# Two PSUM banks for the values and a written-out order in the local blocks of a hybrid transformer kernel

## The chip, the cores and the metric

One Trainium2 chip, all 8 of its cores. Core c works on batch c mod 4; the two cores of a batch do the same work up to the last attention, where each takes half of the queries. Nothing is exchanged. The metric is the device time in microseconds (us) of the slowest core. TensorE (PE), VectorE (DVE), ScalarE (ACT), GpSimd (POOL) and SyncE (SP, which issues DMAs) each run their own program in order and meet at semaphores.

## What is computed

`x` is 4 x 512 x 128. Four attention and four feed-forward layers are added to it in turn. Two of the eight are the same "local block" `_L0_ffn_ref` with the same weights, itself 6 layers deep; they are what the change touches and where most of the time goes. Cut to what matters:

```python
for i in range(6):
    x = attn_layer(shift_tokens(x), Wqkv[i], q_scale[i], k_scale[i], Wo[i]) + x
    x = ffn_layer(shift_tokens(x), ln_g[i], ln_b[i], W1[i], b1[i], W2[i], b2[i]) + x

def attn_layer(x, ...):                       # 16 heads of 64, window 32
    q, k, v = split(x @ Wqkv)                 # 128 -> 3 * 1024
    q, k = rotate(l2norm(q) * qs), rotate(l2norm(k) * ksc)
    sim = 8 * q @ k.T                         # each window sees itself and the one before
    return softmax(where(mask, -max, sim)) @ v @ Wo
def ffn_layer(x, ...):                        # 128 -> 2 * 341 -> 128
    a, gate = split((layernorm(x) * g + b) @ W1 + b1)
    return a * gelu(gate) @ W2 + b2
```

## The kernel before

`build` makes the stages one after another; `local_block` is made twice. `weave` runs the stages of an engine in a row, each a Python generator that yields after a step, and lets the first steps of the next stage join the host's steps near its end.

Inside `local_block` the work is cut into 24 **tiles** of 128 tokens (4 tiles a layer, 6 layers). A tile n has two **slabs** m = 2n and 2n + 1 of 8 heads each. `project(m)` makes queries and keys of a slab (two 128x512 fp32 products, L482) in two banks, PJ. ScalarE squares them (`square`, L654), VectorE multiplies them with the rotation tables (`rotate_straight`, L810, and `rotate_crossed`, L818, which ends the use of PJ) and sums the squares (L824); GpSimd adds the halves (L416) and scales the rows with the inverse norms (L427) that ScalarE made with Ln (L672) and Exp (L676). `turn_queries` (L488) and `turn_keys` (L502) transpose a slab on TensorE; ScalarE copies the queries (L666), VectorE the keys (L829). `score` (L521) adds to a band mask that ScalarE wrote into the bank (`set_band`, L690); VectorE takes the row maxima (L793); ScalarE makes the exponentials (`exponentials`, 8 instructions, L683); then sums, reciprocals, `normalise` on GpSimd (L435) and `turn_weights` on VectorE (L839). `values(v)` (L532) makes the values of one window of 32 tokens, four to a tile, already multiplied with the output weights; ScalarE copies them (`keep_values`, L662). `weigh_values` (L548) sums weights times values. Then the feed-forward (FF) part of the tile: `turn_out` (L556), `centre` (L562), `variance` (L566), ScalarE's norm (L700, L704, L708), `gate` (L575), `value` (L582), `gelu` (L723) between two loads of ScalarE's function tables (L760, L762), `gated` on VectorE (L856), `project_out` (L588), and `add_ff` (L862), which ends the tile. `project(2n)` of the next layer waits for `add_ff(n - 4)`.

The banks: PJ is 0 and 1, turned queries (TQ) 2, turned keys (TK) 3, which FF_VALUE, the output of `value`, shares; scores (SB) 4, values (VP) 5, PO 6, FF rows (FB) 7. With one bank for the values, `values(v)` waits for the copy of v - 1.

The order is the same on every engine program: a loop over 29 **rounds** of two steps. In round r each operation works on tile r - lag, with a lag of 0 to 4 written by hand, and `tile(r, lag)` gives none where there is no such tile:

```python
ROUNDS = TILES + 5
PJ, TQ, TK, SB, VP, PO, FB = ps[:, 0:2, :], ps[:, 2, :], ps[:, 3, :], ps[:, 4, :], ps[:, 5, :], ps[:, 6, :], ps[:, 7, :]
for r in range(ROUNDS):
    if (n := tile(r, 4)) is not None:
        project_out(n)
```

So rounds 0 to 4 and 24 to 28 hold only part of the operations, in the places that they have in a full round. No values are made in round 0, and `project_out(n)` stands at the head of round n + 4.

## Time and profile before

| | us |
|---|---|
| median of 3 runs (lowest, highest) | 1160.02 (1159.53, 1160.22) |
| the profiled execution, its own time | 1161.47 |
| its span, slowest core (1) | 1159.7 |
| busy TensorE / ScalarE / VectorE / GpSimd | 1049.1 / 892.5 / 862.8 / 604.8 |
| spans of the 8 cores | 1148.5 to 1159.7 |
| granted TensorE clock, mean, by core | 0.947 to 0.958 |

The span is the time from the first to the last instruction of the slowest core; the run's own time is 1.8 us more. A busy time is the union of an engine's instructions. TensorE's instructions overlap: where several of one kind follow each other, the time from the start of one group to the start of the next is what it costs, and this is shorter than the duration shown.

### The profile page before, as it was taken

What the parts mean: (1) busy time and instruction counts of PE and PEld (TensorE: products, weight loads), DVE (VectorE), ACT (ScalarE), POOL (GpSimd) and SP (SyncE); (2) the same over time, 40 slices, a digit from 0 to 9 for tenths busy, and PEclk for the clock granted to TensorE, in tenths of its full rate; (3) what the DMA queues carried; (4) which work ended last, traced back from release to release, by engine and by line L of the source; (5) the groups of instructions that cost most, each with busy time, mean ns of one, the idle gap of its engine ahead of it and who ended that gap; (6) DMA issues with size and microseconds to landing.
All of it is one profiled execution on the core that took longest, in us unless ns stands there. A gap on an engine that the chain in (4) does not pass through costs nothing. (4 is left out here: it accounts for less than half of the span.)

```text
span 1159.7 us, 35256 instructions; the slowest of 8 cores (1148.5 to 1159.7 us)
## 1 busy us (share of the span) xinstructions
PE 1049.1 (90%) x14466; PEld 624.5 (54%) x14466; DVE 862.8 (74%) x1486; ACT 892.5 (77%) x2234; POOL 604.8 (52%) x504
## 2 busy tenths in 40 slices
PE   6797699999999999996795999999999999968697
PEld 2531256666666556664452466666666665644254
DVE  5572488989989898973654789899998989844372
ACT  4575379999999889994282699999999998964354
POOL 3020387767677867651021776777777776620020
PEclk9999799999999999996796999999999999978798
DMA  6932202011112100000322011111102000000020
GB/s 179 265 148 91 91 3 75 20 39 38 57 38 64 39 20 3 3 3 1 89 93 91 2 39 39 57 38 57 39 21 75 24 11 3 3 19 21 1 60 6
DMA packets 28528, 56.97 MB, mean 49 GB/s; under 512 B 4188, under 2 KB 20554, under 8 KB 24528
## 3 DMA queue, kind: packets, MB, share of 16 engines
q1 hardware_dynamic: 27336, 47.83, 13.4%
q10 hardware_dynamic: 1032, 6.88, 1.6%
q8 instruction: 115, 1.88, 0.7%
q14 instruction: 45, 0.37, 0.1%
HBM read 46.00 MB, written 8.59 MB: 47 GB/s over the span
## 5 line engine op out<-in xcount | busy, mean ns | idle before, releaser
L416 POOL TENSOR_TENSOR ra<-ra,rb 128x1024 f32<-128x1024 f32 x96 | 226.7, 2362 | 52.2 <-DVE rb L818 52.2
L532 PE MATMUL ps<-wvo,z 128*32 128x512 f32 x1536 | 204.7, 604 | 1.4 <-ACT vs L662 1.4
L482 PE MATMUL ps<-wq,z 128*128 128x512 f32 x384 | 190.6, 620 | 13.0 <-DVE rb L818 8.6
L427 POOL TENSOR_TENSOR qkr<-ra,inv 128x1024 f32<-128x1024 f32 x96 | 182.6, 1903 | 6.7
L683 ACT ACTIVATE pr<-ps,neg 128x64 f32<-128x64 f32 x768 | 167.2, 333 | 3.2 <-DVE neg L793 0.2
L662 ACT ACTIVATE vs<-ps 128x512 f32<-128x512 f32 x192 | 116.6, 607 | 18.9 <-PE ps L532 18.4
L824 DVE TENSOR_REDUCE ssq<-sq 128x16 f32<-128x1024 f32 x96 | 116.5, 1214 | 19.7 <-ACT sq L654 19.6
L435 POOL TENSOR_TENSOR pn<-pr,rden 128x512 f32<-128x512 f32 x96 | 100.1, 1043 | 47.9 <-DVE rden L799 47.7
L810 DVE TENSOR_TENSOR ra<-ps,rope 128x1024 f32<-128x1024 f32 x96 | 116.6, 1215 | 8.4 <-ACT sq L654 8.4
L548 PEld LDWEIGHTS ps<-vs,pt 128*32 128x32 f32 x2976 | 87.4, 110 | 56.6 <-issue 53.7
L818 DVE TENSOR_TENSOR rb<-ps,rope 128x1024 f32<-128x1024 f32 x96 | 116.4, 1212 | 0.0
L654 ACT ACTIVATE sq<-ps 128x1024 f32<-128x1024 f32 x96 | 98.1, 1022 | 23.0 <-PE ps L482 22.7
L482 PEld LDWEIGHTS ps<-wq,z 128*128 128x128 f32 x384 | 69.6, 202 | 67.6 <-issue 55.8
L521 PE MATMUL ps<-kt,qt 64*32 64x64 f32 x6144 | 105.5, 218 | 0.4 <-issue 0.4
L548 PE MATMUL ps<-vs,pt 128*32 128x128 f32 x2976 | 101.8, 273 | 0.6 <-DVE pt L839 0.4
L521 PEld LDWEIGHTS ps<-kt,qt 64*32 64x32 f32 x6144 | 90.1, 107 | 20.7 <-issue 13.8
L420 POOL TENSOR_SCALAR ssq<-ssq 128x16 f32<-128x16 f32 x96 | 23.4, 244 | 148.4 <-DVE ssq L824 148.4
L793 DVE TENSOR_REDUCE neg<-ps 128x8 f32<-128x512 f32 x96 | 65.8, 685 | 38.6 <-PE ps L521 38.2
L1658 DVE TENSOR_REDUCE nm<-ps 128x1 f32<-128x512 f32 (+3 forms) x128 | 65.7, 581 | 21.7 <-PE ps L1348 21.6
L829 DVE COPY kt<-ps 128x512 f32<-128x512 f32 x96 | 65.8, 685 | 6.9 <-PE ps L502 5.6
L833 DVE TENSOR_REDUCE den<-pr 128x8 f32<-128x512 f32 x96 | 65.4, 681 | 4.2 <-ACT pr L683 2.8
L488 PE MATMUL ps<-ident,qkr 128*128 128x128 f32 x384 | 61.2, 283 | 7.2 <-POOL qkr L427 7.2
(318 smaller groups left out, 1941.7 us busy)
## 6 DMA issues: line engine op xcount, KB each, us to landing
wvo<-wvo_scratch SPq DMA_DIRECT2D x12, 1024.0 KB, 5.0
wq<-in_L_ffn_Wqkv SPq DMA_DIRECT2D x12, 1024.0 KB, 5.2
wvo_scratch<-pt ACTq DMA_DIRECT2D x6, 1024.0 KB, 6.8
w<-in_L_ffn_W SPq DMA_DIRECT2D x12, 341.0 KB
pt<-in_L_ffn_Wqkv SPq DMA_DIRECT2D x6, 512.0 KB, 8.2
pt<-in_L_ffn_Wo SPq DMA_DIRECT2D x6, 512.0 KB, 10.4
w<-in_L_ffn_W SPq DMA_DIRECT2D x12, 128.0 KB
ks<-norm_key_pieces SPq DMA_DIRECT2D x9, 96.0 KB
```

Of the source, the lines that this page charges most:

```text
L416: pool.tensor_tensor(ra[:, m % 2, :, :], ra[:, m % 2, :, :], rb[:, :, :], ALU.add).then_inc(sum_done.sem, 1)
L427: pool.tensor_tensor(qkr[:, m % 2, :, :].rearrange("p s (h c) -> p (s h) c", c=HD), ra[:, m % 2, :, :].rearrange("p s (h c) -> p (s h) c", ...
L435: pool.tensor_tensor(pn[:, m % 2, :, :], pr[:, m % 2, :, :], rden[:, m % 2, :, None].to_broadcast([P, 8, KEYS]), ALU.mult).then_inc(pn_don ...
L482: pe.matmul(PJ[:, qk, :], z[:, tile_cols(n)], wq[l % 2][:, at:at + 512], start=True, stop=True).then_inc(pj_ready.sem, 1)
L521: last = pe.matmul(SB[32 * j:32 * j + 32, at:at + KEYS], qt[rows, m % 2, (2 * i + p) * TB + w, :], kt[rows, 4 * up + 2 * i + p, t * P + w ...
L532: last = pe.matmul(VP[32 * j:32 * j + 32, :], z[:, w * WIN:w * WIN + WIN], wvo[l % 2][:, j, :], start=True, stop=True)
L548: last = pe.matmul(PO[32 * w:32 * w + 32, t * P:t * P + P], pt[:, m % 2, i * TB + w, half, :], vs[:, v, 2 * up + i, :], start=up == 0 and ...
L662: act.activation(vs[:, w, :, :].rearrange("p u c -> p (u c)"), VP, ACT.Copy).then_inc(v_kept.sem, 1)
L683: last = act.activation(pr[:, m % 2, i, :], SB[:, i * KEYS:i * KEYS + KEYS], ACT.Exp, bias=neg[:, m % 2, i:i + 1])
L810: dve.tensor_tensor(ra[:, m % 2, :, :].rearrange("p s (h c) -> p s h c", c=HD), both, table, ALU.mult)
L818: dve.tensor_tensor(rb[:, :, :].rearrange("p s (h e c) -> p s h e c", h=8, e=2), swapped, table, ALU.mult).then_inc(rope_done.sem, 1)
L824: dve.tensor_reduce(ssq[:, m % 2, :], sq[:, :, :].rearrange("p s (h c) -> p (s h) c", c=HD), AX.X, ALU.add).then_inc(ss_done.sem, 1)
```

## The change

1. Banks: the values get two (3 and 4), used in turn, so `values(v)` waits for the copy of v - 2. Turned queries, turned keys and FF_VALUE share bank 2. The scores move to bank 5.
2. Waits follow: `turn_queries(m)` waits for the copy of the keys before it (and for `gated` of the tile whose FF_VALUE lay in the bank), `turn_keys(m)` for the copy of the queries of m. `values` of the first window of a tile waits for `add_ff` of the tile four before.
3. Order: rounds 5 to 18 are a loop with a new order; what comes before and after is written out, in 10 and 20 steps, so that the number of steps stays 58. `project_out(n)` now stands in the round of `gate(n)`, and the values of tile r are made in round r (before: r + 1 and r + 2). No operation is added or dropped.

```diff
-    ROUNDS = TILES + 5
-    N_STEPS = 2 * ROUNDS
+    FIRST_ROUND, LAST_ROUND = 5, 19
+    N_STEPS = 2 * (TILES + 5)
-    PJ, TQ, TK, SB, VP, PO, FB = ps[:, 0:2, :], ps[:, 2, :], ps[:, 3, :], ps[:, 4, :], ps[:, 5, :], ps[:, 6, :], ps[:, 7, :]
+    PJ, TQ, TK, SB, VP, PO, FB = ps[:, 0:2, :], ps[:, 2, :], ps[:, 2, :], ps[:, 5, :], ps[:, 3:5, :], ps[:, 6, :], ps[:, 7, :]
...
         def turn_keys(m):
             pe.wait_ge(qkr_done.sem, qkr_done.at(m + 1))
             n, up = divmod(m, 2)
             if up == 0:
+                pe.wait_ge(q_kept.sem, q_kept.at(2 * n + 1))
+            else:
+                pe.wait_ge(q_kept.sem, q_kept.at(2 * n + 2))
...
         def values(v):
             l, w = divmod(v, WINDOWS)
+            if w % TB == 0 and v >= WINDOWS:
+                pe.wait_ge(z_ffn.sem, z_ffn.at(v // TB - TB + 1))
...
-            if v:
-                pe.wait_ge(v_kept.sem, v_kept.at(v))
+            if v >= 2:
+                pe.wait_ge(v_kept.sem, v_kept.at(v - 1))
...
+        for r in range(FIRST_ROUND, LAST_ROUND):
+            turn_queries(2 * (r - 1))
+            turn_out(r - 3)
+            project(2 * r, 0)
+            project(2 * r, 1)
+            turn_keys(2 * (r - 1))
+            centre(r - 3)
+            values(4 * r)
+            values(4 * r + 1)
+            variance(r - 3)
+            turn_queries(2 * (r - 1) + 1)
+            score(2 * (r - 1))
+            yield
+            turn_keys(2 * (r - 1) + 1)
+            project(2 * r + 1, 0)
+            project(2 * r + 1, 1)
+            gate(r - 3)
+            value(r - 3)
+            values(4 * r + 2)
+            weigh_values(2 * (r - 2))
+            values(4 * r + 3)
+            weigh_values(2 * (r - 2) + 1)
+            project_out(r - 3)
+            score(2 * (r - 1) + 1)
+            yield
```

**TensorE, start of the first local block.** Before (L482 projections, L488 and L502 turned queries and keys, L509 and L521 scores, L532 values):

```order
L482 MATMUL ps<-wq_79,z 128x512 x4
L488 MATMUL ps<-ident,qkr_94 128x128 x4
L502 MATMUL ps<-ident,qkr_94 128x128 x4
L482 MATMUL ps<-wq_79,z 128x512 x2
L509 MATMUL ps<-band_85,ident_5 128x512
L521 MATMUL ps<-kt_95,qt_99 32x64 x32
L532 MATMUL ps<-wvo_80,z 32x512 x8
```

With the change (L583 projections, L639 values, L596 and L607 turned queries and keys, L614 and L626 scores):

```order
L583 MATMUL ps<-wq_79,z 128x512 x2
L639 MATMUL ps<-wvo_80,z 32x512 x16
L583 MATMUL ps<-wq_79,z 128x512 x2
L639 MATMUL ps<-wvo_80,z 32x512 x16
L583 MATMUL ps<-wq_79,z 128x512 x2
L596 MATMUL ps<-ident,qkr_94 128x128 x4
L639 MATMUL ps<-wvo_80,z 32x512 x12
L607 MATMUL ps<-ident,qkr_94 128x128 x4
L583 MATMUL ps<-wq_79,z 128x512 x2
L596 MATMUL ps<-ident,qkr_94 128x128 x4
```

All 16 windows of the first layer can be made at once, since `z` is whole; 44 of the 64 instructions that make them now stand ahead of the first scores, where none stood.

**TensorE, second half of a steady round** (L575 gate, L582 value, L548 weighing, L588 `project_out`). Before:

```order
L482 MATMUL ps<-wq_89,z 128x512 x2
L488 MATMUL ps<-ident,qkr_94 128x128 x4
L575 MATMUL ps<-fh_108,w_49_86 128x128 x2
L575 MATMUL ps<-fh_108,w_49_86 85x128
L582 MATMUL ps<-fh_108,w_49_86 128x128 x2
L582 MATMUL ps<-fh_108,w_49_86 85x128
L532 MATMUL ps<-wvo_90,z 32x512 x4
L548 MATMUL ps<-vs_96,pt_105 32x128 x14
L521 MATMUL ps<-kt_95,qt_99 32x64 x32
L488 MATMUL ps<-ident,qkr_94 128x128 x4
L588 MATMUL ps<-fm_110,w_50_87 128x128 x3
L502 MATMUL ps<-ident,qkr_94 128x128 x4
```

With the change (L682, L689, L655, L695):

```order
L583 MATMUL ps<-wq_89,z 128x512 x2
L682 MATMUL ps<-fh_108,w_49_86 128x128 x2
L682 MATMUL ps<-fh_108,w_49_86 85x128
L689 MATMUL ps<-fh_108,w_49_86 128x128 x2
L689 MATMUL ps<-fh_108,w_49_86 85x128
L639 MATMUL ps<-wvo_90,z 32x512 x4
L655 MATMUL ps<-vs_96,pt_105 32x128 x14
L639 MATMUL ps<-wvo_90,z 32x512 x4
L655 MATMUL ps<-vs_96,pt_105 32x128 x14
L695 MATMUL ps<-fm_110,w_50_87 128x128 x3
L626 MATMUL ps<-kt_95,qt_99 32x64 x32
L596 MATMUL ps<-ident,qkr_94 128x128 x4
```

Two windows of values and both weighings now lie between `value` and `project_out`, which moved ahead of the scores.

**ScalarE, from the scaling of the norm (L715, now L1052) to the second table load.** Before (L690 band, L672 and L676 norms, L654 squares, L666 queries):

```order
L715 ACTIVATE fh_108<-fh_108,ffc 128x128
L662 ACTIVATE vs_96<-ps 128x512
L690 ACTIVATE ps<-bandf_84 128x512
L672 ACTIVATE inv_98<-ssq_97 128x16
L676 ACTIVATE inv_98<-inv_98,small 128x16
L654 ACTIVATE sq_88<-ps 128x1024
L666 ACTIVATE qt_99<-ps 128x512
L760 ACT_TABLE_LOAD
L723 ACTIVATE gl_109<-ps,ffc 128x128 x2
L723 ACTIVATE gl_109<-ps,ffc 85x128
L762 ACT_TABLE_LOAD
```

With the change (L1020 exponentials, L991 squares, L1009 and L1013 norms, L999 values, L1027 band):

```order
L1052 ACTIVATE fh_108<-fh_108,ffc 128x128
L1020 ACTIVATE pr_100<-ps,neg_101 128x64 x8
L991 ACTIVATE sq_88<-ps 128x1024
L1009 ACTIVATE inv_98<-ssq_97 128x16
L1013 ACTIVATE inv_98<-inv_98,small 128x16
L1169 ACT_TABLE_LOAD
L1060 ACTIVATE gl_109<-ps,ffc 128x128 x2
L1060 ACTIVATE gl_109<-ps,ffc 85x128
L999 ACTIVATE vs_96<-ps 128x512
L1027 ACTIVATE ps<-bandf_84 128x512
L1173 ACT_TABLE_LOAD
```

One set of exponentials now stands between the scaling and the gelu; the copy of the queries, of one window of values and the band went elsewhere.

## Rows read from the trace of the kernel before

**Rows 1.** Stretch, its us, busy PE, PEld, DVE, ACT, POOL, clock, DMA share, GB/s
```profile
120.10:197.80 77.70, 68.80 (x983) 38.13 (x983) 58.34 (x82) 52.98 (x141) 51.16 (x39) 0.89 0.09 33
197.80:424.83 227.03, 223.56 (x3748) 141.45 (x3745) 204.54 (x335) 211.81 (x555) 166.51 (x125) 1.00 0.13 43
...
505.28:540.20 34.92, 26.41 (x385) 18.35 (x383) 16.95 (x43) 25.68 (x66) 7.34 (x5) 0.89 0.01 2
...
697.80:923.10 225.30, 225.30 (x3763) 142.76 (x3762) 203.82 (x337) 213.54 (x560) 162.13 (x122) 1.00 0.13 42
...
128.00:139.00 11.00, 8.34 (x16) 3.56 (x15) 4.33 (x5) 2.55 (x6) 7.93 (x6) 0.50 0.01 1
```

**Rows 2.** TensorE timeline, a steady round of the second block: start, us, line, out<-in, count
```profile
729.48 0.66 PE L488 MATMUL ps<-ident,qkr 128*128 128x128 f32 x4
729.97 0.83 PE L588 MATMUL ps<-fm,w 128*128 128x128 f32 x6
...
735.81 1.07 PE L532 MATMUL ps<-wvo,z 128*32 128x512 f32 x8
736.70 1.06 PE L548 MATMUL ps<-vs,pt 128*32 128x128 f32 x32
737.60 1.07 PE L532 MATMUL ps<-wvo,z 128*32 128x512 f32 x8
738.60 0.66 PE L502 MATMUL ps<-ident,qkr 128*128 128x128 f32 x4
```

**Rows 3.** TensorE timeline, start of the first block: four projections
```profile
120.18 3.35 PE L482 MATMUL ps<-wq,z 128*128 128x512 f32 x4 [2.41 <-issue]
127.18 3.78 PE L482 MATMUL ps<-wq,z 128*128 128x512 f32 x4 [3.65 <-DVE rb L818]
...
172.75 1.88 PE L482 MATMUL ps<-wq,z 128*128 128x512 f32 x4
...
198.16 1.88 PE L482 MATMUL ps<-wq,z 128*128 128x512 f32 x4
```

**Rows 4.** ScalarE, then VectorE, start of the first block
```profile
123.64 1.02 ACT L654 ACTIVATE sq<-ps 128x1024 f32<-128x1024 f32 x1 [4.54 <-PE ps L482]
...
125.91 1.22 DVE L818 TENSOR_TENSOR rb<-ps,rope 128x1024 f32<-128x1024 f32 x1
```

**Rows 5.** ScalarE timeline, the same steady round as in the second group
```profile
736.95 0.60 ACT L662 ACTIVATE vs<-ps 128x512 f32<-128x512 f32 x1 [0.32 <-PE ps L532]
737.44 1.74 ACT L683 ACTIVATE pr<-ps,neg 128x64 f32<-128x64 f32 x8
739.01 0.55 ACT L715 ACTIVATE fh<-fh,ffc 128x128 f32<-128x128 f32 x1
...
740.70 0.31 ACT L676 ACTIVATE inv<-inv,small 128x16 f32<-128x16 f32 x1
741.01 1.02 ACT L654 ACTIVATE sq<-ps 128x1024 f32<-128x1024 f32 x1
741.93 0.59 ACT L666 ACTIVATE qt<-ps 128x512 f32<-128x512 f32 x1
742.54 1.28 ACT L760 ACT_TABLE_LOAD   x1
743.83 0.87 ACT L723 ACTIVATE gl<-ps,ffc 128x128 f32<-128x128 f32 x3
```

**Rows 6.** VectorE in that round: the FF norm's product, the gating product
```profile
738.40 0.28 DVE L849 TENSOR_TENSOR fh<-ps,fq 128x128 f32<-128x128 f32 x1
...
744.81 0.86 DVE L856 SCALAR_TENSOR_TENSOR fm<-ps,ffc,gl 128x128 f32<-128x128 f32 x3 [0.39 <-ACT gl L723]
```

**Rows 7.** The page's costliest groups: the row maxima on VectorE
```profile
L793 DVE TENSOR_REDUCE neg<-ps 128x8 f32<-128x512 f32 x96 | 65.8, 685 | 38.6 <-PE ps L521 38.2
```

**Rows 8.** End of the first block: last scores, then the last update of z
```profile
517.72 1.10 PE L521 MATMUL ps<-kt,qt 64*32 64x64 f32 x64
...
539.44 0.72 DVE L862 SCALAR_TENSOR_TENSOR z<-ps,ffc,za 64x128 f32<-64x128 f32 x2 [1.74 <-PE ps L588]
```

More of the change, by code:

```diff
@@ L448, in gpsimd @@
             yield
[L449 to L457 removed]
+        layer_tables(1)
+        layer_tables(2)
+        layer_tables(3)
+        yield
+        guard_sums(0)
+        add_rotated(0)
```

1080 lines of the change are left out of this document (921 added, 159 removed).

## The prediction

> **What bounds the kernel now.** First I read the busy shares by stretch [rows 1]. In fourteen steady rounds of the second block (697.80 to 923.10) TensorE is busy 225.30 of 225.30 us at full clock: it is the bound, with 225.30 / 14 = 16.09 us a round. ScalarE is close behind (213.54, 95%), VectorE at 203.82 (90%). So an order can shorten a steady round only by making TensorE's own instructions cheaper, and lengthens it as soon as a chain through ScalarE takes more than 16.09. The same stretch of the first block (197.80 to 424.83) holds 3.5 us of TensorE idle, where the next stage's clears on GpSimd stand in the way; I leave them as they are. The room lies at the two ends of a block: in the first 77.70 us TensorE is busy 68.80 at a mean clock of 0.89, in the last 34.92 it is busy 26.41 at 0.89.
>
> **The start of a block.** Before, the first projection starts at 120.18, the second at 127.18, the eighth at 172.75 and the eleventh at 198.16 [rows 3]. Counted from `z` (120.1), that is 0.1, 7.1, 52.6 and 78.1. Between the second and the eighth lie 45.6 / 6 = 7.6 us each. From 128 to 139 the granted clock is 0.50, the 1.2 GHz level, after TensorE was busy 8.34 of 11 us there with holes between [rows 1]. The floor is lower: the square starts at 123.64, the crossed rotation at 125.91 and ends at 127.13, and the next projection starts 0.05 later, so 3.54 from square to projection; with a projection of 1.88 at full clock [rows 3] and 0.04 to hand over it makes 5.46 a slab [rows 3, 4]. The old order stands above it, since VectorE has sums and copies ahead of the rotations and TensorE's queue has holes.
>
> I laid the written-out start on these durations, each engine in its new order, each wait by the step it names. The projections then start at 0.1, 8.0, 13.4, 18.9, 25.1, 30.5, 36.2, 42.1, 55.9, 62.8 and 72.2 us from `z`. The second comes 0.9 late, since four windows of values stand before it, at half clock at first. The next six take 34.1 / 6 = 5.7 each, 0.2 above the floor, because the copy of the keys and the row maxima come before a rotation. This wins 10.5 us up to the eighth. Part is given back at the ninth (13.8): VectorE holds the crossed rotation of slab 7 until the gating of tile 0, and the scores of slab 5 wait for a band behind gelu, its two table loads and the exponentials of slab 4. At the eleventh 78.1 - 72.2 = **5.9 us** are left.
>
> A second count bounds this. Up to round 5 the old order issues 59 us of TensorE work in 75.7 us, 16.7 lost. The new order has 5 more windows of values (0.9 to 1.0 each [rows 2]) and one `project_out` done, less one turn of queries: 64 us. My layout ends at 71.5, so it loses 7.5. Fewer than 5 lost is not credible, as the first 8 us wait for one slab at half clock; that gives a gain of 8.4. At the other end, if every slab costs 0.5 more than laid out, the gain is 1.
>
> **A steady round.** Before, a window of values costs 0.89 us when the weighing follows and 1.00 when a full-width instruction does; the weighing costs 0.90 before values [rows 2]. The new round goes once, not twice, from values straight to a full-width instruction. 16.09 - 0.11 = 15.98 us, if nothing waits.
>
> Now the chain that could be longer. From `project_out` on, TensorE takes what it took before from there to the second values, 735.81 - 729.97 = 5.84, and one more window (0.89) and one more turn (0.49, [rows 2]) until the odd queries are turned: 7.22. They end 0.66 + 0.04 later: 7.92. ScalarE then does, one behind the other: the copy of the queries 0.49, the Exp of the FF norm 0.31; 0.04 and the product on VectorE 0.28 [rows 6]; the row maxima 0.69 [rows 7] and 0.04; eight exponentials 1.57; a square 0.92; Ln and Exp 0.31 each; the table load 1.29; gelu 0.87 [rows 5]; 0.11, the gating product 0.86 [rows 6], 0.06, and `project_out` may start again. That is 8.15, so the loop takes 16.07 us, where the overlaps are counted scantily. In the old order the copy of the queries stood just ahead of the table load [rows 5]; now the maxima, a set of exponentials and the norms lie between them, which is what makes the loop long. 16.07 against 15.98 is a tie; I take 16.1, **no change**, with 15.98 and 16.5 as ends. Over 14 loop rounds in 2 blocks: -3 to +11 us.
>
> **The shared bank.** The turn of the keys must wait for ScalarE's copy of the queries. In a pair side by side that would be 0.66 [rows 2] + 0.04 + 0.59 [rows 5] + 0.04 less the 0.49 it takes anyway, 0.84 a slab. The new order puts a projection or the scores between the two turns, over 1 us: the even slab has 0.9 to spare, the odd one 0.1. `value` waits for the copy of the odd keys, which VectorE makes after the maxima and a sum of squares; by my layout it ends 0.1 before TensorE comes. Cost nothing; the covers are the scores and the gate, and each tenth that they fall short is paid 28 times, 2.8 us.
>
> The row shows values followed by other work without a hole even with one bank [rows 2]. Against the sharing speaks the Trainium skill, Perfetto Trace Analysis, "Matmuls": independent groups of matmuls should go through different PSUM banks, so that one is copied out while the next runs. By it the values would gain and the turns lose; the sum by it is the third rival's.
>
> **The end of a block.** From the last scores (517.72) to the last `add_ff` (539.44 + 0.72) lie 22.4 us [rows 8]. This is one dependency after another through the FF part of tiles 22 and 23, which the new order has in the same sequence. Ahead of it TensorE has 4.9 us less left to do, but ScalarE at 95% [rows 1] has only the few copies less. I take **1 us** a block, from 0 to 4. The next stage's first steps keep their places among the 58.
>
> **Sum.** 2 x (5.9 + 1.0) = 13.8, steady 0. The profiled execution took 1161.5 us (span 1159.7 and 1.8 around it), so 1147.7; the median is 1.5 lower than that execution, which makes **1146** us, ratio 0.988.
>
> **The rivals.**
> - *The steady loop stretches.* Gelu comes after a whole set of exponentials and a square; if maxima, VectorE's products and hand-overs are late by a little each, the loop takes 17.0 in place of 16.1: 28 x 0.9 = 25, less 14, +11: 1171. It decides from (13.8 + 2.3) / 28 = 0.58 a round. For it: ScalarE's load and five hand-overs in one loop. Against: my count, which has 16.07. Chance 0.08.
> - *TensorE gains it all.* The start loses only 5 us (8.4 won), the round falls to 15.98, the end gives 3: 2 x (8.4 + 1.5 + 3) = 26, 1134. For: the values fill every hole. Against: VectorE needs 5.46 a slab. Chance 0.14.
> - *The one bank shows.* Each of two turns a round waits 0.35 for its copy: 28 x 0.7 = 20, less 14: 1166. Against: the covers above. Chance 0.05.
> - *The start wins little*, for GpSimd and VectorE set it and the ninth slab gives all back: 2 x 1.5 = 3, 1157. For: 4.6 of 10.5 go there already. Chance 0.11.
>
> **How the numbers follow.** A change within 0.2% (2.3 us) can't be told from none here. My forecast has 0.62, with a range of its own of 1138 to 1154 (start 3 to 8 a block, round -0.1 to +0.2). Faster: 0.62 + 0.14 and half of the last rival, 0.82; the same: the rest of it, 0.05; slower: 0.08 + 0.05 = 0.13. The range 1135 to 1160 leaves out both slower cases and the lower half of the second rival.
>
> **What would show it.** Right: the eighth projection of a block 41 to 44 us after `z`, the eleventh 71 to 74; a stretch of 14 rounds of 224 to 226 us in block 2; full clock from about 8 us on; last scores to the end 22 us. Wrong: TensorE idle in every round ahead of `project_out` with VectorE's gating as releaser, or ahead of the turned keys with ScalarE's copy; the eleventh projection later than 76.

## The result, and the profile after

The changed kernel takes 1155.42 us (median of 6 runs; 1154.73 the lowest), the kernel before beside it 1159.97: a ratio of 0.9965 (0.995 to 0.998). The forecast was 1146 us. So it is faster, but it won 4.6 us where 13.8 were forecast. (In some runs of either kernel the cores of one die get a lower clock; the ratios leave those runs out.)

The profiled execution is core 7's, span 1153.5. These are the stretches that answer to [rows 1]: start of the first block, its fourteen loop rounds, the fourteen of the second block, and the second block from its last scores to its end. Columns: stretch, us, busy PE, PEld, DVE, ACT, POOL, clock, DMA share, GB/s.

```profile
122.70:196.28 73.58, 70.70 (x1012) 37.74 (x1013) 56.97 (x80) 54.92 (x142) 47.76 (x35) 0.94 0.14 51
196.28:427.59 231.31, 225.08 (x3765) 147.13 (x3764) 204.68 (x339) 209.14 (x560) 169.81 (x128) 0.99 0.12 38
694.88:918.86 223.98, 223.43 (x3765) 145.68 (x3764) 202.00 (x337) 208.92 (x560) 164.29 (x125) 1.00 0.12 38
1008.83:1034.09 25.26, 16.83 (x192) 13.02 (x188) 9.20 (x27) 14.45 (x32) 7.50 (x5) 0.73 0.00 1
```

Three things stand here. The start is shorter (73.58 against 77.70). The second block's rounds are a little shorter (223.98 against 225.30), but the first block's are longer (231.31 against 227.03), with 6.23 us of TensorE idle where there were 3.5. And from the last scores to the end it takes 25.3 us where it took 22.4 [rows 8], at a mean clock of 0.73. Over the eight cores this last stretch took 22.6 us in block 1 and 22.7 in block 2 before, and takes 24.9 and 24.2 now.

One core could mislead, since cores differ by some us. So I read the ends of `z` and of `add_ff` and the starts of the projections on every core of both traces. Means over the cores, in us (before; after):

| | block 1 | block 2 |
|---|---|---|
| `z` to the 8th projection | 51.5; 43.0 | 52.4; 42.8 |
| `z` to the 11th projection | 77.0; 72.7 | 77.8; 72.3 |
| fourteen loop rounds | 229.7; 231.7 | 225.4; 224.1 |
| from there to the block's end | 113.2; 114.5 | 114.4; 114.2 |
| whole block | 419.9; 418.9 | 417.5; 410.6 |

The second block won 6.9, which is what was forecast for a block, though it is put together otherwise (5.5 at the start, 1.3 in the rounds, 0.1 at the end); the first won 1.0. Outside the two blocks the mean core got 2.2 us slower (the mean span fell by 5.7, from 1154.5 to 1148.8): 0.7 faster ahead of the first block, 1.0 slower between the blocks and 1.9 behind the second.

**The steady round.** TensorE, second block, from a projection to the next scores and then from the odd slab's weighing to the next even projection:

```profile
697.34 1.92 PE L639 MATMUL ps<-wvo,z 128*32 128x512 f32 x16
699.19 0.49 PE L673 MATMUL ps<-fq,mean_w 128*128 128x128 f32 x2
699.51 0.60 PE L596 MATMUL ps<-ident,qkr 128*128 128x128 f32 x4
700.04 1.10 PE L626 MATMUL ps<-kt,qt 64*32 64x64 f32 x64
...
708.30 0.94 PE L695 MATMUL ps<-fm,w 128*128 128x128 f32 x6
709.17 1.10 PE L626 MATMUL ps<-kt,qt 64*32 64x64 f32 x64
```

Two windows of values stand side by side, and no row has an idle time in brackets: the round is 15.94 us (694.86 to 710.80), against 16.09.

**Where the first block lost.** GpSimd, the round in which the next stage's first steps come in (L2008, L2010 and L2003 are its clears):

```profile
375.52 2.05 POOL L430 TENSOR_TENSOR pn<-pr,rden 128x512 f32<-128x512 f32 x2 [0.82 <-DVE rden L1384]
377.50 1.81 POOL L2008 MEMSET va<- 128x2048 f32 x1
...
379.63 3.52 POOL L2003 MEMSET ks<- 128x4096 f32 x1
383.23 2.37 POOL L411 TENSOR_TENSOR ra<-ra,rb 128x1024 f32<-128x1024 f32 x1
385.56 0.25 POOL L415 TENSOR_SCALAR ssq<-ssq 128x16 f32<-128x16 f32 x1
```

ScalarE in the same microseconds, then TensorE:

```profile
385.84 0.22 ACT L1009 ACTIVATE inv<-ssq 128x16 f32<-128x16 f32 x1 [4.42 <-POOL ssq L415]
...
386.42 1.28 ACT L1169 ACT_TABLE_LOAD   x1
387.71 0.87 ACT L1060 ACTIVATE gl<-ps,ffc 128x128 f32<-128x128 f32 x3
```

```profile
384.14 1.06 PE L655 MATMUL ps<-vs,pt 128*32 128x128 f32 x32
389.60 1.45 PE L695 MATMUL ps<-fm,w 128*128 128x128 f32 x6 [4.40 <-DVE fm L1441]
```

Read from the end to the start: `project_out` waits 4.40 for VectorE's gating, which waits for gelu, which stands on ScalarE behind a Ln that waits 4.42 for GpSimd's guard of the even slab (L415, a small step on its sums of squares ahead of the Ln), which stands behind 5.5 us of clears. The round loses more than the wait, since the granted clock falls behind it, to the lower of the two levels:

```profile
389.80:393.20 3.40, 3.40 (x72) 3.00 (x72) 1.80 (x4) 2.12 (x5) 2.35 (x1) 0.51 0.01 2
```

In the kernel before, an Ln stands ahead of gelu as well, but no Ln waits for the clears (L1213 and what follows). They come in on GpSimd behind both guards of the tile. GpSimd, then ScalarE:

```profile
382.68 0.24 POOL L420 TENSOR_SCALAR ssq<-ssq 128x16 f32<-128x16 f32 x1 [2.68 <-DVE ssq L824]
...
387.25 0.24 POOL L420 TENSOR_SCALAR ssq<-ssq 128x16 f32<-128x16 f32 x1
387.43 1.81 POOL L1213 MEMSET va<- 128x2048 f32 x1
```

```profile
383.16 0.28 ACT L672 ACTIVATE inv<-ssq 128x16 f32<-128x16 f32 x1
...
386.61 0.87 ACT L723 ACTIVATE gl<-ps,ffc 128x128 f32<-128x128 f32 x3
...
389.29 0.21 ACT L672 ACTIVATE inv<-ssq 128x16 f32<-128x16 f32 x1
```

On each of the eight cores two rounds stand out. Before, they are those of slabs 34 and 36: the first took 18.1 us on five cores and 19.8 on three (2, 5 and 7, whose clock was at 0.50 for 3.4 us in it), the second 17.9, against 16.1: 4.5 over in the mean. Now they are those of slabs 32 and 34, with 22.2 and 18.1 in the mean, against 15.94: 8.4 over.

### The profile page after: what moved, and what is told of

Its sections match the earlier page's. It is cut to its first block, busy times and chain, and to the rows that moved or that the text cites. A ratio compares the mean times of both kernels' runs of the same rounds, so it can differ in the third digit from the quotient of the medians.

```text
span 1153.5 us, 35288 instructions; the slowest of 8 cores (1144.8 to 1153.5 us)
## 1 busy us (share of the span) xinstructions
PE 1049.0 (91%) x14466; PEld 634.1 (55%) x14466; DVE 855.9 (74%) x1486; ACT 880.8 (76%) x2234; POOL 606.7 (53%) x504
## 3 DMA queue, kind: packets, MB, share of 16 engines
q8 instruction: 115, 1.88, 0.7%
## 4 chain that ended last, share of the span: by engine, by line
PE 45%; ACT 9%; DVE 8%; issue 3%; DMA 1%; SPq 0%; POOL 0%; DVEq 0%; ACTq 0%
PE ps L639 8%; PE ps L583 7%; PE ps L626 4%; PE ps L655 4%; PE ps L695 2%; PE ps L596 2%; ACT pr L1020 2%; PE ps L607 2%; PE ps L682 2%; PE ps L689 2%; DVE ra L1395 1%; DVE rb L1403 1%; DMA qs<-latent_query_pieces 1%; ACT sq L991 1%; PE ps L673 1%
## 5 line engine op out<-in xcount | busy, mean ns | idle before, releaser
L411 POOL TENSOR_TENSOR ra<-ra,rb 128x1024 f32<-128x1024 f32 x96 | 226.7, 2361 | 69.0 <-DVE rb L1403 68.8
L422 POOL TENSOR_TENSOR qkr<-ra,inv 128x1024 f32<-128x1024 f32 x96 | 182.7, 1903 | 47.8 <-ACT inv L1013 42.3
L639 PE MATMUL ps<-wvo,z 128*32 128x512 f32 x1536 | 198.5, 608 | 0.0
L583 PE MATMUL ps<-wq,z 128*128 128x512 f32 x384 | 184.7, 604 | 4.4 <-issue 4.2
L1020 ACT ACTIVATE pr<-ps,neg 128x64 f32<-128x64 f32 x768 | 167.9, 333 | 10.9 <-DVE neg L1378 6.3
L999 ACT ACTIVATE vs<-ps 128x512 f32<-128x512 f32 x192 | 115.0, 606 | 10.8 <-PE ps L639 10.7
L991 ACT ACTIVATE sq<-ps 128x1024 f32<-128x1024 f32 x96 | 102.2, 1065 | 19.2 <-PE ps L583 18.8
L655 PEld LDWEIGHTS ps<-vs,pt 128*32 128x32 f32 x2976 | 88.3, 112 | 46.2 <-issue 35.6
L626 PE MATMUL ps<-kt,qt 64*32 64x64 f32 x6144 | 106.5, 219 | 1.9 <-DVE kt L1414 1.0
L655 PE MATMUL ps<-vs,pt 128*32 128x128 f32 x2976 | 107.1, 279 | 1.2 <-issue 1.2
L626 PEld LDWEIGHTS ps<-kt,qt 64*32 64x32 f32 x6144 | 90.9, 108 | 21.0 <-issue 10.9
L583 PEld LDWEIGHTS ps<-wq,z 128*128 128x128 f32 x384 | 66.2, 192 | 56.6 <-issue 51.9
L1003 ACT ACTIVATE qt<-ps 128x512 f32<-128x512 f32 x96 | 57.3, 597 | 23.1 <-PE ps L596 20.9
L639 PEld LDWEIGHTS ps<-wvo,z 128*32 128x32 f32 x1536 | 40.5, 110 | 61.7 <-issue 49.2
```

What stands on the lines that cost most here:

```text
L411: pool.tensor_tensor(ra[:, m % 2, :, :], ra[:, m % 2, :, :], rb[:, :, :], ALU.add).then_inc(sum_done.sem, 1)
L422: pool.tensor_tensor(qkr[:, m % 2, :, :].rearrange("p s (h c) -> p (s h) c", c=HD), ra[:, m % 2, :, :].rearrange("p s (h c) -> p (s h) c", ...
L583: pe.matmul(PJ[:, qk, :], z[:, tile_cols(n)], wq[l % 2][:, at:at + 512], start=True, stop=True).then_inc(pj_ready.sem, 1)
L626: last = pe.matmul(SB[32 * j:32 * j + 32, at:at + KEYS], qt[rows, m % 2, (2 * i + p) * TB + w, :], kt[rows, 4 * up + 2 * i + p, t * P + w ...
L639: last = pe.matmul(VP[32 * j:32 * j + 32, v % 2, :], z[:, w * WIN:w * WIN + WIN], wvo[l % 2][:, j, :], start=True, stop=True)
L655: last = pe.matmul(PO[32 * w:32 * w + 32, t * P:t * P + P], pt[:, m % 2, i * TB + w, half, :], vs[:, v, 2 * up + i, :], start=up == 0 and ...
```

## The experiments

Fourteen runs, most of them with one edit to the changed kernel, each timed beside the kernel before on its own chip. The changed kernel itself ran on the first chip and, as `again`, on a second, where `guest`, `pieces`, `cast`, `tail`, `guest_tail`, `all` and `split` ran too. `hold`, `sums_first`, `banks` and `best` ran on a third chip, `gelu_first` and `cast_act` on a fourth. Where these are set beside `again`, two chips are compared; the kernel before had a mean span of 1155.1, 1155.0, 1154.8 and 1154.1 us in the four sets of runs on the last three chips.

The table gives the ratio, the "mean core" (the mean of the eight cores' spans in us, over the runs that the ratio counts), and from the traces (means over cores, us) the first block, its two long rounds, and the stretch from slab 38's projection to the block's end, for both blocks. For block 1 of `tail` the six cores that had full clock there are taken.

| kernel | ratio (95%) | mean core | block 1 | rounds of slabs 32, 34 | end, blocks 1, 2 |
|---|---|---|---|---|---|
| changed, first chip | 0.9965 (0.995 to 0.998) | 1148.4 | 418.9 | 22.2, 18.1 | 114.5, 114.2 |
| `again` | 0.9914 (0.9891 to 0.9936) | 1145.0 | 417.4 | 22.3, 18.3 | 114.4, 114.4 |
| `guest` | 0.9914 (0.9892 to 0.9936) | 1142.1 | 413.9 | 15.9, 21.2 | 114.5, 114.1 |
| `pieces` | 0.9863 (0.9846 to 0.988) | 1138.7 | 410.9 | 15.9, 17.9 | 114.0, 114.3 |
| `gelu_first` | 0.9902 (0.9883 to 0.9922) | 1142.6 | 412.3 | 17.6, 17.9 | 114.1, 114.6 |
| `cast_act` | 0.9916 (0.989 to 0.9941) | 1142.8 | 414.0 | 22.3, 16.2 | 112.9, 115.0 |
| `tail` | 0.99 (0.988 to 0.9921) | 1142.0 | 415.0 | 22.3, 18.3 | 111.9, 112.4 |
| `best` | 0.9815 (0.9796 to 0.9834) | 1133.4 | 407.3 | 15.9, 15.9 | 112.2, 112.4 |

The time of a run is that of its slowest core, and lies 4.5 to 9.9 us above its mean core in the runs of the changed kernel. A gain of 3 us can be plain in the mean core and not be seen in the ratio.

### The changed kernel once more

> The changed kernel itself, for a base on this chip beside the three others. Expected as measured before: 0.9965 of the kernel before (0.995 to 0.998), some 1155 us; were it at 0.991, the gains of the other edits would be the chip's and not theirs.

It was at 0.9914, some 1151 us: the second of the two values that the text names. So a ratio of 0.9914 of another edit is no gain, and edits are compared with `again`, best by the mean core and by the stretches of the trace. What differs from the first chip is TensorE's granted clock early in the block. TensorE has hardly a hole on either; 130 to 150 us, core 7 of the changed kernel on the first chip, then core 0 of `again` (columns as above):

```profile
130.00:150.00 20.00, 20.00 (x171) 7.81 (x168) 12.14 (x12) 11.89 (x28) 14.41 (x10) 0.86 0.00 1
```

```profile
130.00:150.00 20.00, 19.57 (x190) 7.44 (x190) 13.38 (x14) 13.69 (x32) 15.99 (x11) 1.00 0.01 1
```

All eight cores had 0.86 to 0.92 there on the first chip, and 1.00 on the second. The eighth projection comes 43.0 and 42.8 us after `z` on the one, 40.8 and 41.2 on the other; at the eleventh 1.7 us a block are left, and these make up 3.4 us, just what the mean cores differ by. The kernel before was not slower on the first chip: its trace has stretches at 0.50 at the start of a block, where its TensorE has holes, but none between that and 1.00.

### GpSimd's clears one step later

```diff
-        block.gpsimd(lambda eng: weave(eng, "gpsimd", stages, joins))
+        block.gpsimd(lambda eng: weave(eng, "gpsimd", stages, [(h, s + GP_LATER * ((h, s) == (2, INTO_FIRST[0])), p) for h, s, p in joins]))
+GP_LATER = 1
```

> GpSimd's steps of the next stage (the clears L2008, L2010, L2003 and what follows them) join the first local block one step later; nothing else moves. Theory: in the changed kernel the two clears of 1.81 and 3.52 us stand on GpSimd between the normalising (L430, 375.52) and add_rotated and guard_sums (L411 383.23, L415 385.56), ScalarE's Ln waits 4.42 us for them, and the first of the two TensorE rounds in which the next stage begins lasts 21.9 us against 15.94 in the steady state. One step later they stand behind the guard's sums: that round comes down to some 18 us, and the whole run is about 4 us under the changed kernel (3 to 6). Rival: the round is long because TensorE and VectorE carry the next stage's own work in it, and GpSimd's place means nothing: no change (within 1 us).

The long round was not cured, it went one on: 15.9 and 21.2 us. Its clears now stand ahead of the odd slab's rows (L411 and L422), for which TensorE waits 1.92 us in the next round (core 0). In sum the two rounds are 5.2 over in place of 8.7, and the first block is 3.5 us shorter than in `again`. The mean core shows 2.9 of it (1142.1 against 1145.0), the ratio none (0.9914). The theory held in the block's length (3.5, forecast 3 to 6) but not in the round: of the 6.4 us that the first long round lost, 2.9 came back in the second.

### The clears in pieces

```diff
+            if kind != "norm" and k == FIRST + 2:
+                pool.memset(ks[0][:, 0:SH // 2, :]...)
+            if kind != "norm" and k == FIRST + 4:
+                pool.memset(ks[0][:, SH // 2:SH, :]...).then_inc(ones_set.sem, 1)
```

> GpSimd's steps of the next stage join the block one step later, and the 3.5 us clear of the key buffer is cut into two halves that stand two and four steps behind the other clears. Theory: one step later alone the long round was still 21.6 us against 15.94 (it had only moved one round on, and the 18.0 us round behind it was gone), because 5.5 us of clears in one step are more than GpSimd waits in a round (about 5 us of 15.9); in pieces of 2 us or less each fits into a wait of its own (2.0 us for VectorE's second rotation), and the long round comes to at most 18.5: 3 us under the kernel with the steps one later, 8 under the changed kernel (5 to 9). Rival: the long round is VectorE's (its cast L2427 of 2.38 us ahead of add_ff): no gain over the steps one later.

(GpSimd's steps are one later, as in `guest`.) This held: 15.9 and 17.9, the first block 6.5 us shorter than in `again`, the mean core 6.3, the ratio 0.9863 (5.9 us below it). On three of the cores the round of slab 36 took 1.7 us more.

### Gelu ahead of the Ln, in one round of each block

```diff
-            log_of_sums(2 * (r - 1))
-            inverse_norms(2 * (r - 1))
+            if r != 17:
+                log_of_sums(2 * (r - 1))
+                inverse_norms(2 * (r - 1))
             act.preload_act_table(ACT.Gelu)
...
             act.preload_act_table_set("natural_log_exp_and_others")
+            if r == 17:
+                log_of_sums(2 * (r - 1))
+                inverse_norms(2 * (r - 1))
```

> In the one loop round in which the next stage's clears begin (r = 17), ScalarE's Ln and Exp of the even slab go behind gelu and the second table load, as in the kernel before; the clears stay where the changed kernel has them. Theory: the clears alone are not the loss, but that in the new order Ln, which waits 4.42 us for GpSimd's guard behind them, stands ahead of gelu, gated and project_out. With gelu first, project_out starts right behind the weighing and TensorE waits only for GpSimd's scaled rows (ready 388.4 in the profile of the changed kernel, TensorE there at 387.2): the long round of 22.1 us (16.1 + 6) falls to 17 to 18.5, 4 to 5 us off the first block. Rival: GpSimd's 5.5 us are late for everything behind them whatever ScalarE does: the round stays above 21.

The round fell to 17.6 on every core, with the clears where they were. TensorE, core 0:

```profile
386.96 0.94 PE L695 MATMUL ps<-fm,w 128*128 128x128 f32 x6
387.83 1.10 PE L626 MATMUL ps<-kt,qt 64*32 64x64 f32 x64
390.31 0.65 PE L596 MATMUL ps<-ident,qkr 128*128 128x128 f32 x4 [1.39 <-POOL qkr L422]
```

No wait ahead of `project_out`, and 1.39 for the scaled rows. So it was not the clears by themselves: it was the clears together with a ScalarE order that has GpSimd's result ahead of gelu.

The edit is made in both blocks, since `local_block` is made twice, and in the second no clears stand in that round. There it is 17.6 too, on every core, with the same wait (core 0):

```profile
883.23 0.66 PE L596 MATMUL ps<-ident,qkr 128*128 128x128 f32 x4 [1.39 <-POOL qkr L422]
```

So with gelu first the clears cost nothing, and the 1.7 that is left of the long round is the price of the order itself: the Ln of the even slab comes late behind the second table load. The forecast of 1.2 for this wait was worked out from when the rows were ready in the changed kernel (388.4); that it came near is luck. In the second block the edit loses 1.7, which is part of why the ratio gained so little.

### The cast, moved on VectorE, and moved to ScalarE

```diff
-            if kind == "latent" and k == FIRST + 3:
+            if kind == "latent" and k == FIRST + 4:
```

> VectorE's two instructions of the next stage (L2426 0.38 us, L2427 2.38 us) go one step later, from between gated and add_ff to behind rotate_crossed, where VectorE waits 2.15 us for ScalarE; GpSimd's stay as in the changed kernel. Theory: they are the second, smaller loss of the changed kernel (the round of 18.0 us behind that of 21.9), so 18.0 falls to 16 and the run is 1 to 2.5 us under the changed kernel. Rival: VectorE's place means nothing, the 18.0 us round is what GpSimd's clears leave behind: no change (within 0.7 us).

Neither held. The second long round went to 16.0 to 16.8, but the next one, 16.0 so far, to 20.1. (Six cores of this profile had a granted clock of 0.81 from 126 to 286 us; these figures are of all cores, the block's length, 420.8 against 417.4, of the two others.) The place was worse, not better. The ratio was 1.0009 (0.9969 to 1.0049); three of its seven runs took 1168 to 1172 us and draw it up, the other four took 1154.4 to 1158.0. Then the cast alone on ScalarE:

```diff
-                dve.tensor_copy(cmask[:, :], tmp[:, 0, :]).then_inc(prep_dve.sem, 1)
+            if kind == "latent" and k == FIRST + 4:
+                act.wait_ge(ld_w.sem, ld_w.at(16 * 6))
+                act.activation(cmask[:, :], tmp[:, 0, :], ACT.Copy).then_inc(prep_dve.sem, 1)
```

> The changed kernel with one edit: the cast of the next stage's mask (L2427) on ScalarE instead of VectorE, one step later. Theory: the cast takes 2.38 us on VectorE because it ends only with GpSimd's addition (408.28 to 410.66 beside 408.23 to 410.58), and it stands ahead of add_ff; on ScalarE it takes 0.30 and the round of 18.1 us behind the long one falls to 16.0 to 16.3, 2 us off the first block. Rival: the 18.1 is what the long round leaves behind: it stays within 0.5 of 18.1, as when the cast was moved on VectorE (there 16.0 to 16.8 in this round, and 20.1 in the next).

The round of 18.3 fell to 16.2 and no other grew: the theory. The first block is 3.4 us shorter than in `again`, as its end came out 1.5 shorter as well (112.9), which was not forecast and has no cause here. The second block is 0.7 longer. The mean core is 2.2 us shorter than that of `again`; the ratio does not show it (0.9916).

### The end of the block

```diff
+        reciprocals(46)
         gated(21)
         row_maxima(47)
         add_ff(21)
+        turn_weights(46)
...
         variance(22)
+        weigh_values(46)
         gate(22)
         value(22)
-        weigh_values(46)
         weigh_values(47)
...
         gelu(22)
+        act.preload_act_table_set("natural_log_exp_and_others")
         keep_out(23)
         ff_square(23)
-        act.preload_act_table_set("natural_log_exp_and_others")
```

> The last steps of the block alone are reordered: reciprocals(46) and turn_weights(46) go ahead of the last z sums, weigh(46) goes ahead of the gate's and the value's products of tile 22, and the logarithm's table is loaded right behind gelu(22) instead of between square and Ln of tile 23. Theory: the 25.3 us from the last scores to the end of the block fall by about 2 us to some 23 (2.2 us by which project_out(22) starts behind gated, some 0.4 of the table), and two blocks give 3 to 5 us of the whole run. Rival: the chain of the last tile (sum, centre, square, variance, Ln, normed, gate, gelu, gated, project out) is the bound from the last weighing on, and what goes ahead of it is only shifted: less than 1 us.

From slab 38 to the end it takes 111.9 and 112.4 us, 2.5 and 2.0 less than in `again`: the theory, 4.5 us in two blocks, of which the mean core shows 3.0. From the last scores to the end it is 22.3 us in either block, less than the 22.6 and 22.7 of the kernel before. In the changed kernel (core 7, TensorE) both weighings stand behind `value(22)`, and at half the clock they have elsewhere: it had fallen to 0.50 behind waits of 0.68, 0.37 and 1.65 us of TensorE between 1012 and 1016:

```profile
1017.16 1.49 PE L689 MATMUL ps<-fh,w 128*128 128x128 f32 x6
1018.58 3.26 PE L655 MATMUL ps<-vs,pt 128*32 128x128 f32 x64
1021.77 0.94 PE L695 MATMUL ps<-fm,w 128*128 128x128 f32 x6
```

```profile
1014.60:1021.20 6.60, 5.47 (x64) 4.99 (x68) 2.48 (x6) 2.87 (x6) 6.49 (x5) 0.50 0.01 2
```

VectorE's gating ended at 1018.69 + 0.86 = 1019.55, so `project_out` starts 2.2 late. In `tail` (core 7) one of the two fills an earlier hole, and `project_out` waits only 0.55 for the gating, with both at full clock:

```profile
1009.34 1.08 PE L655 MATMUL ps<-vs,pt 128*32 128x128 f32 x32
...
1012.58 1.08 PE L655 MATMUL ps<-vs,pt 128*32 128x128 f32 x32
1014.21 0.93 PE L695 MATMUL ps<-fm,w 128*128 128x128 f32 x6 [0.55 <-DVE fm L1441]
```

### The steady round

```diff
             values(4 * r)
+            variance(r - 3)
             values(4 * r + 1)
-            variance(r - 3)
```

> In each steady round variance(r-3) goes back between values(4r) and values(4r+1), as it stood before the change. Theory: the steady round of 15.94 us (16.09 before the change) is shorter because TensorE makes one change less between the values' products and the full-width ones, at 0.10 to 0.15 us each: 14 rounds and two blocks give 3 to 4 us more than the changed kernel. Rival: the 0.15 us comes from waits that the new order took away, and the place of variance is nothing: within 1 us.

The round went from 15.94 to 16.22, on every core: 0.28, twice the theory's 0.10 to 0.15; both blocks are 4.4 us longer than in `again`. This is the theory's side, and the rival, with less than 1 us, is out. The ratio was 1.0013 (0.9981 to 1.0046). TensorE in `split`, to be set beside the rows of the steady round above:

```profile
741.69 1.06 PE L639 MATMUL ps<-wvo,z 128*32 128x512 f32 x8
742.68 0.49 PE L673 MATMUL ps<-fq,mean_w 128*128 128x128 f32 x2
743.10 1.07 PE L639 MATMUL ps<-wvo,z 128*32 128x512 f32 x8
744.10 0.66 PE L596 MATMUL ps<-ident,qkr 128*128 128x128 f32 x4
744.68 1.10 PE L626 MATMUL ps<-kt,qt 64*32 64x64 f32 x64
```

From first values to scores 2.99, above 2.70. Two windows apart cost 0.99 and 1.00, together 1.85: 0.14. The variance costs 0.42 between them and 0.32 behind them, 0.10. The queries 0.58 and 0.53, 0.05. No waits in either. So the price of the switch is spread over the instructions beside it.

### The banks alone

The kernel before in its old order, with two banks for the values, the queries, keys and FF values in one, and the waits for that.

```diff
-    PJ, TQ, TK, SB, VP, PO, FB = ps[:, 0:2, :], ps[:, 2, :], ps[:, 3, :], ps[:, 4, :], ps[:, 5, :], ps[:, 6, :], ps[:, 7, :]
+    PJ, TQ, TK, SB, VP, PO, FB = ps[:, 0:2, :], ps[:, 2, :], ps[:, 2, :], ps[:, 5, :], ps[:, 3:5, :], ps[:, 6, :], ps[:, 7, :]
```

> The kernel before in its own order, with only the banks of the change: two banks for the values, and queries, keys and FF values in one, each with the waits that this needs (the FF values wait for the queries' copy, the even queries for gated). Theory: the new order is what makes the shared bank free; in the old one queries(2r) stand right behind scores and wait for gated, and keys, queries and FF values follow each other closely, so that each steady round of 16.09 us gains 0.5 to 2 us of waits: 15 to 60 us slower than the kernel before, ratio 1.013 to 1.05. Rival: a copy out of the bank is always done by the time of the next write, and the second bank for the values gives the 0.15 us a round: same or up to 4 us faster.

Ratio 1.0417 (1.0397 to 1.0438), the round 17.11 in place of 16.09. Of the 1.02, `value` has 0.7 (from the gate to it 1.37, 0.67 in the kernel before): it waits for the copy of the odd queries (ScalarE, from 212.23, 0.59 us), as the edit makes it.

```profile
211.11 0.60 PE L493 MATMUL ps<-ident,qkr 128*128 128x128 f32 x4
211.55 0.83 PE L577 MATMUL ps<-fh,w 128*128 128x128 f32 x6
212.92 0.90 PE L587 MATMUL ps<-fh,w 128*128 128x128 f32 x6 [0.55 <-issue]
```

Another 0.27 stands between `project_out` and the keys. Against it, the second bank for the values brought nothing that can be seen; in this order no wait for the first was there to be saved [rows 2].

### The start

In `hold` the values 0 to 15 and their copies stand late, just ahead of the tiles that need them; in `sums_first` VectorE has the first four sums ahead of the rotations.

```diff
         project(0, 0)
         project(0, 1)
-        values(0)
-        values(1)
-        values(2)
-        values(3)
         project(1, 0)
```

> The first layer's values 0 to 16 and their copies on ScalarE go from the earliest places to just ahead of the tiles that need them (values 0 to 3 ahead of weigh_values(0), and so on); all else of the changed kernel's start stands. Theory of the prediction: the start is shorter because these products (0.46 us each) and copies (0.59 us each) run in the holes in which TensorE waits for VectorE's rotations. Then some 13 of them come into busy rounds: the eleventh projection of each block, at 70.9 us after z on this chip, starts 3 to 7 us later and the run is 6 to 14 us over the changed kernel. Rival: the gain is the order of VectorE's work and the holes are there later as well (13 us lie between the eighth and the ninth projection): the eleventh projection moves by less than 1 us.

The eleventh projection comes at 86.2 and 86.3 us (71.1 and 70.5 in `again`), and the ratio is 1.0193 (1.0173 to 1.0214). It is the theory's side, at twice its size: 15 us a block. And the theory's reason is at most part of it. A window costs TensorE 0.9 us and not 0.46, so 13 of them are 12 us. But 7.8 and 7.6 us are lost already at the eighth projection (48.7 and 48.8, against 40.8 and 41.2), ahead of which fewer windows stand in `hold` than in `again`. What differs there is that TensorE stands idle, waiting for the rotations, and that its granted clock goes down. Core 0 of `hold`, then the three projections of this stretch:

```profile
126.70:147.00 20.30, 12.16 (x25) 5.20 (x25) 10.83 (x10) 3.86 (x8) 11.46 (x8) 0.75 0.06 18
```

```profile
128.90 3.66 PE L583 MATMUL ps<-wq,z 128*128 128x512 f32 x4 [3.65 <-DVE rb L1403]
136.06 3.49 PE L583 MATMUL ps<-wq,z 128*128 128x512 f32 x4 [3.50 <-DVE rb L1403]
...
143.05 3.41 PE L583 MATMUL ps<-wq,z 128*128 128x512 f32 x4 [1.18 <-DVE rb L1403]
```

A projection takes 1.88 us at full clock [rows 3]; here it takes 3.4 to 3.7, and the next rotation waits for it. From 128 to 146 us the clock was 0.50 to 0.72 on the eight cores of `hold`, 1.00 on those of `again`, and 0.98 to 1.00 on those of `sums_first`, which ran on the chip of `hold`. So the values in the holes do not only use time that was free: with them the clock stays up. How much of the 15 us each part is, no run separates.

```diff
-        rotate_straight(0)
-        rotate_crossed(0)
         sum_squares(0)
+        rotate_straight(0)
+        rotate_crossed(0)
```

> On VectorE the first four sums of squares go ahead of the two rotations of their part instead of behind them, as they stood in the kernel before; nothing else. Theory: the first projections follow each other at 5.6 us because each waits for the rotation, so with a sum of 1.2 us ahead of it they come at 6.8 us, the eighth starts up to 4.8 us later, and 3 to 5 us of that are left at the eleventh: 6 to 10 us for the two blocks. Rival: the sum gives the inverse norms and the turned parts sooner, which the scores of the first tiles wait for, and the chain from there to the eleventh projection is the bound: the first four come later but the eleventh moves by less than 1 us.

The eighth comes at 45.3 and 45.8 (40.8 and 41.2), the eleventh at 75.4 and 76.1: 4.3 and 5.6 us later. The theory held; next to nothing of the delay is given back by the eleventh. The ratio was 1.0027 (0.9994 to 1.0059); three of its ten runs took 1172 to 1175 us, the other seven 1158.3 to 1162.3, with a mean core 8.9 us over that of `again` (forecast 6 to 10). Both parts, values in holes and rotations first, are needed.

### Together

> Both of the two edits (GpSimd's steps of the next stage one step later; the last steps of the block reordered). The one lies in the first block's middle rounds, the other at the end of both blocks, and they share nothing: the sum of the two, about 8 us under the changed kernel by the theories, so near 1147; by the two rivals no change. If either gain is taken back by the next stage, the sum is less than its parts.

0.9866 (0.9828 to 0.9904), three runs: 0.0048 below `again`, 5.6 us, not 8. The mean core is at 1138.0, 7.0 below.

> Clears in pieces, cast one step later, last steps of the block reordered. By the theories the three add up: some 8 for the next stage's work in the first block, 1 to 2 for the cast, 6 to 8 for the ends of the two blocks (the reordered end by itself was 0.990 of the kernel before against 0.9965 of the changed kernel): about 15 us under the changed kernel, near 1140, ratio to the kernel before 0.983. Rival: the long round has one bound that either edit alone reaches, and the sum is 11 us under, as with the steps one later and the reordered end (0.9866).

0.9895 (0.9854 to 0.9936), while its trace has the first block at 411.0 and ends of 112.0 and 112.3. With the cast moved on VectorE the round of slab 36 was 18.6 to 20.2: that is the part that does not add up. The time was forecast too low here, also for the three of its four runs that took 1142.0 to 1145.2 us; the fourth took 1157.

> The clears in pieces (as in the run of that name), the last steps of the block reordered, and the cast L2427 not on VectorE at all but on ScalarE as a copy of 128x128, four steps into the next stage. The cast one step later on VectorE cost 4.1 us in its new place instead of 2.1 in its old one. Theory: any place on VectorE costs about its 2.4 us, as VectorE's work ahead of the next projection is the chain; on ScalarE the copy takes 0.3 us in a wait and the rounds of the next stage's start all come down to 16.3 or less. First block about 405 us on most cores (407 to 408 by the second block's length plus the clears), the run 11 to 14 us under the changed kernel on this chip, ratio 0.980 to 0.982. Rival: what costs there is not the cast but the clears in pieces: no better than all three edits with VectorE's cast (0.9895 to 0.9863).

0.9815 (0.9796 to 0.9834), 1139.0 us: clears in pieces, cast on ScalarE, end reordered. The two long rounds are gone on all eight cores. The theory held: 11.5 us below `again` by the ratio, 11.6 by the mean core, and a first block of 407.3. This is faster than the kernel before by 1.85% and than the changed kernel by 1.0% (0.9815 against 0.9914, on two chips). Fourteen rounds of the first block, core 1:

```profile
191.00:414.20 223.20, 223.19 (x3764) 145.69 (x3763) 202.23 (x338) 209.11 (x562) 169.28 (x129) 1.00 0.12 39
```

## Why the prediction was right and wrong

**What it had right.** Faster, and by the start: from the second on the first projections do follow at 5.6 to 6.7 us, VectorE's rotation sets that pace (`sums_first`), and the values fill the holes (`hold`). That the clock stays up with them, which the forecast's floor of 5.46 us a slab takes for granted, `hold` shows as well. The bank that queries, keys and FF values share costs nothing in the new order: no wait for it stands in the steady round. That this hangs on the order is shown by `banks`. Of the Trainium skill's rule (Perfetto Trace Analysis, "Matmuls") the half about losing holds: groups put into one bank paid 1.02 a round in the old order. The half about gaining did not: two banks for the values won nothing there. The new order with one bank for the values was not tried, so what the second bank is worth where two windows stand side by side is open.

**The step that failed.** It reads: "The same stretch of the first block holds 3.5 us of TensorE idle, where the next stage's clears on GpSimd stand in the way; I leave them as they are." The clears kept their places among the 58 steps, and yet the two long rounds lose 8.4 us instead of 4.5. I costed the woven-in steps by these places and not by what stands behind them on the engines. In the old order they fell behind both guards of the tile; in the new one they fall ahead of the even slab's guard, and ScalarE has the Ln that needs this guard ahead of gelu. I had counted that very loop, Ln and Exp ahead of the table load, at 16.07 against 15.98, a tie with no slack in it; a wait of 4.42 in it could only come out as one of TensorE, and the clock fell behind it. `gelu_first` shows it: the order of two instructions on ScalarE is worth 4.7 of the round.

**The second step that failed** is the end of the block, forecast as "the same sequence" with 1 us won. It was not the same: the weighings had gone behind `value`, a table load between square and Ln of the last tile. `tail` shows what this cost, 4.5 us in two blocks. I did not lay this part out as I did the start.

None of the signs named for being wrong came up, and of those for being right only two failed: the last stretch (24.9 and 24.2 us, not 22) and the full clock. No sign looked at the rounds of the first block, where most was lost.

**The terms that were mis-sized**, in us for both blocks, forecast and measured on the first chip. The fourteen rounds of block 1 are 1.9 longer; with 14 x 0.15 = 2.1 won as in a steady round, that leaves 4.0 to the next stage's steps, and 2.1 + 1.3 to the steady rounds:

| term | forecast gain | measured |
|---|---|---|
| start | 11.8 | 9.7 (4.2 + 5.5) |
| steady rounds | 0 | 3.4 |
| the next stage's steps, block 1 | 0 | -4.0 |
| end of the block | 2 | -1.2 |
| outside the blocks | 0 | -2.2 |
| sum, mean of cores | 13.8 | 5.7 |

The start lacks 2.1. The new start came at 72.7 and 72.3, where 72.2 had been laid out; most of what is lacking lies in the old one, since 78.1 was read from core 1 in the first block, the latest of the eight, and the cores' means are 77.0 and 77.8. That the new one came so near is in part luck: "full clock from about 8 us on" was so on the second chip (eleventh projection at 71.1 and 70.5, earlier than laid out), and not on the first. The steady round came out 0.15 shorter; the forecast had 15.98 as one end and called it a tie. Its 0.11 for one switch less was too small by `split` (0.28), and some 0.13 is paid elsewhere, since `project_out` now takes 0.87 ahead of scores. The steady gain in the second block is 1.3 and not 2.1, for three reasons in the trace. Cores 2 and 3 have rounds of 16.2 to 16.7 in which the clock was granted at 0.81 for some 4 us (core 2 from 736.6 to 740.8). On all eight cores the last of the fourteen is 16.2, where `project_out` waits for the gating (0.23 on core 7): the chain that was counted at a tie. And on cores 5 and 7 one round is 16.2 and 16.5, with a wait of 0.33 on core 7 for which the trace names no releaser.

Why 4.6 in the medians where the mean core won 5.7: the terms compare one execution of each kernel, 1161.47 and 1155.26 us, and that of the kernel before lay 1.5 above its median. On the second chip the same two kernels differ by 10 us, by the ratio as in the mean core; 3.4 of what the chips differ by goes with the clock at the start of the blocks. Why the mean core lost 2.2 outside the blocks is open; in `again` it is 1.1 there.

## What to carry to other kernels

When an order is rewritten, lay out also the places where another stage's steps are woven in: their cost is set by what stands in order behind them, not by their own length alone, and a loop counted as a tie has nothing left to absorb them. In a round that takes in foreign work on an engine, keep results of that engine behind, not ahead of, the instruction on which the tightest loop turns; but only there, as the same swap cost 1.7 us in a round without foreign work. Count a hole in TensorE's queue early in a block for more than its length, since the clock can go down with it (`hold`). And judge small edits by stretches of the trace and by the mean of all cores, with the base run on the same chip: here the same kernel gave 0.9965 and 0.9914.

## What the hardware showed that I had not expected

**A cast on VectorE that ends when GpSimd ends.** The cast of 128x128 took 1.26, 2.34 and 2.38 us. Kernel before, core 1, VectorE and GpSimd (L398 is a product for the next layer's tables); then the changed kernel, core 7:

```profile
410.20 1.26 DVE L1632 CAST cmask<-raw 128x128 bf16<-128x128 f32 x1
...
410.06 1.32 POOL L398 TENSOR_TENSOR rope<-base,scales 128x512 f32<-128x512 f32 x1
```

```profile
408.23 2.35 POOL L411 TENSOR_TENSOR ra<-ra,rb 128x1024 f32<-128x1024 f32 x1 [2.07 <-DVE rb L1403]
408.28 2.38 DVE L2427 CAST cmask<-raw 128x128 bf16<-128x128 f32 x1
```

Ends: 411.46 and 411.38; 410.66 and 410.58; and in `cast` 418.86 beside 418.78. Each time the cast started just after GpSimd and ended 0.08 after it. On ScalarE it took 0.30. By the Trainium skill (SBUF — State Buffer, "Who interferes with whom"), a VectorE copy or cast can take the pair of SBUF ports that it shares with GpSimd, and whoever comes second is blocked for the other's whole instruction. The three pairs of rows agree, and so does a cast of four times as many elements later in the changed kernel, which stands beside an idle GpSimd (core 7):

```profile
1049.24 0.42 DVE L2930 CAST cmask<-mask 128x512 bf16<-128x512 f32 x1
```

**The granted clock of a busy TensorE can fall under 1.** On the first chip, core 7 had full clock from 127 us on, TensorE busy throughout, and then, still without a hole:

```profile
134.20:149.00 14.80, 14.80 (x142) 5.85 (x134) 9.52 (x11) 7.92 (x18) 10.51 (x8) 0.81 0.01 2
```

0.81 is neither of the levels 0.50 and 1.00 that stand around it. All eight cores had such a stretch, of 8.6 to 15.2 us in the first block, and full clock after it though TensorE was no less busy; on the second chip the same program had 1.00. It goes with 1.7 us a block here. Six cores of `cast` had the same level for 160 us, with steady rounds of 19.1 us in place of 15.9.
